# Last three batches of a quantised dense stage: another order on VectorE, the clip of the last rows in their copy from PSUM, and matmuls on ones ahead of the last transposes

**Profiler page.** The page is one execution under the profiler, slowest core; times in us unless marked ns, Lnnn a source line. Parts: engine busy times, 40 slices in busy tenths (PEclk is TensorE's granted clock), DMA queues, the critical chain, the costliest instruction groups (busy, mean ns, idle before and its releaser), DMA issues.

```text
span 428.2 us, 6178 instructions
## 1 busy us (share of the span) xinstructions
PE 388.3 (91%) x2070; PEld 318.1 (74%) x2070; DVE 263.9 (62%) x508; ACT 205.6 (48%) x510; POOL 181.2 (42%) x187
## 2 busy tenths in 40 slices
PE   0899799888899999999998899999999999999941
PEld 0668598457788887888887788888788888888830
DVE  1565854556534447633367458768687778858875
ACT  3366173553422334244567566656655566556111
POOL 0684973844911100048234324343646465454310
PEclk9999989999999999999999999999999999999975
DMA  7999841405254699799984848393837649320201
GB/s 280 395 319 332 298 132 73 171 0 142 95 175 131 193 339 378 258 256 321 357 259 121 188 133 196 93 230 94 195 89 205 167 152 230 92 61 20 78 26 49
DMA packets 43120, 78.41 MB, mean 183 GB/s; under 512 B 4304, under 2 KB 29008, under 8 KB 41424
## 3 DMA queue, kind: packets, MB, share of 16 engines
q1 hardware_dynamic: 41824, 75.78, 58.5%
q10 hardware_dynamic: 1264, 2.23, 1.5%
HBM read 45.48 MB, written 29.36 MB: 175 GB/s over the span
## 4 chain that ended last, share of the span: by engine, by line
PE 76%; DVE 8%; DMA 4%; ACT 4%; POOL 4%; issue 2%; SPq 1%; ACTq 0%; DVEq 0%; POOLq 0%
PE psum L87 14%; PE psum L88 14%; PE psum L89 14%; PE psum L1453 5%; PE psum L1480 4%; PE psum L1482 4%; PE psum L1481 4%; DMA q_t<-q_scratch 3%; PE psum L1369 2%; PE psum L1368 2%; PE psum L1367 2%; PE psum L1319 2%; DMA consts_sb<-in_consts 2%; PE psum L1332 2%; POOL ffn_lo L501 1%
## 5 line engine op out<-in xcount | busy, mean ns | idle before, releaser
L506 POOL TENSOR_TENSOR probs<-probs,small_all 128x1024 f32<-128x1024 f32 x32 | 60.6, 1894 | 83.1 <-DVE small_all L1041 83.1
L687 ACT ACTIVATE probs<-psum,small_all 128x256 f32<-128x256 f32 x128 | 59.2, 484 | 3.2 <-DVE small_all L1034 3.2
L696 ACT CAST p_t<-psum 128x512 fp32r<-128x512 f32 x64 | 34.4, 591 | 38.8 <-PE psum L1453 38.7
L1053 DVE TENSOR_TENSOR o_t<-psum,o_t 96x512 fp32r<-96x512 f32 x32 | 22.0, 686 | 41.9 <-ACT o_t L703 41.7
L963 DVE SCALAR_TENSOR_TENSOR stage<-psum,stage 128x512 fp32r<-128x512 f32 x24 | 16.6, 691 | 42.9 <-ACT stage L656 42.9
L1034 DVE TENSOR_REDUCE small_all<-psum 128x4 f32<-128x1024 f32 x32 | 38.8, 1214 | 3.9 <-PE psum L89 3.2
L1046 DVE TENSOR_TENSOR p_t<-psum,p_t 128x512 fp32r<-128x512 f32 x64 | 40.9, 679 | 0.0
L87 PE MATMUL psum<-hid_hi,q_hi 128*128 128x512 f32 x96 | 38.0, 396 | 1.7 <-DVE stage_v L956 1.7
L87 PE MATMUL psum<-k_t,q_t 96*128 96x256 f32 x128 | 37.6, 294 | 1.3 <-DMA q_t<-q_scratch 1.3
L656 ACT ACTIVATE stage<-psum 128x512 fp32r<-128x512 f32 x24 | 14.4, 598 | 50.3 <-PE psum L89 48.1
L89 PE MATMUL psum<-hid_hi,q_lo 128*128 128x512 f32 x96 | 37.5, 390 | 0.0
(11 more groups left out here) (174 smaller groups left out, 992.8 us busy)
## 6 DMA issues: line engine op xcount, KB each, us to landing
q_t<-q_scratch SPq DMA_DIRECT2D x8, 1536.0 KB, 12.1
q_scratch<-stage SPq DMA_DIRECT2D x24, 384.0 KB, 6.5
v_scratch<-stage_v SPq DMA_DIRECT2D x16, 384.0 KB, 3.2
k_t<-k_scratch SPq DMA_DIRECT2D x8, 768.0 KB, 6.1
val<-v_scratch SPq DMA_DIRECT2D x8, 768.0 KB, 4.5
k_scratch<-stage SPq DMA_DIRECT2D x12, 384.0 KB, 3.0
q_raw<-in_w_q SPq DMA_DIRECT2D x6, 512.0 KB, 8.2
q_scratch<-stage SPq DMA_DIRECT2D x24, 128.0 KB, 6.8
```

The lines of the kernel that those rows point to most:

```text
L506: nc.gpsimd.tensor_tensor(probs[j % 3][:], probs[j % 3][:], rinv[j % 2][:].unsqueeze(2).to_broadcast([P, G, 2 * P]), ALU.mult)\
L687: ins = nc.scalar.activation(probs[j % 3][:, h, :], scores(j)[:, h, :], ACT.Exp, bias=neg_max[j % 2][:, h:h + 1], accum_out=rsum[j % 2][:, ...
L696: nc.scalar.copy(p_t[j % 2][:, HI, c, :], bank(PT_BANK[c])).then_inc(pt_hi, 1)
```

**Starting point.**

| | before |
|---|---|
| time of three runs, us | 430.05 (429.28 to 431.65) |
| profiled execution, us | 429.95 |
| span of its trace, us | 428.2 |
| busy: TensorE, VectorE, ScalarE, GpSimd | 91%, 62%, 48%, 42% |
| granted TensorE clock, 408.0 to 412.7 us | 1.00 |
| 412.7 to 415.0 us | 0.55 |
| 415.0 to 420.0 us | 0.50 |
| TensorE's last merge matmul (L1501) starts, ends | 410.20, 410.48 |
| transposes of batch 6 (L1513) take | 0.40 |
| bias of batch 6 (L1114) takes | 0.68 |
| residual of batch 7 (L1074) starts | 411.52 |
| guard against zero (L1016) of batch 7 to the next start | 0.20 |
| integers of batch 7 (L1098) end | 416.70 |
| dense scaling of batch 7 (L1105) starts | 420.63 |
| ScalarE's copy of batch 7's transposes (L710) takes | 0.58 |
| GpSimd's clip in the loop (L532) takes | 0.61 |
| last quantisation (L1135) starts | 423.44 |
| last VectorE instruction (L1141) ends | 425.63 |

**Computes.**

```python
def _fake_quant(x, bits, axis):
    bound = float(2 ** (bits - 1) - 1)
    absmax = jnp.max(jnp.abs(x), axis=axis, keepdims=True)
    scale = absmax / bound
    scale = jnp.where(scale == 0.0, 1.0, scale)
    return jnp.round(jnp.clip(x / scale, -bound, bound)) * scale
...
x = x + _L1_xattn_ref(_layernorm(x), ctx_4096, Wq, Wk, Wv, Wo)   # out @ Wo.T
h = _layernorm(x)
y = fake_quant(h, 8, -1) @ fake_quant(kernel, 8, 0)
y = y + fake_quant(bias, 16, -1)
x = x + fake_quant(y, 8, -1)
```

**Change tried.** VectorE's order after the loop is another one: the bias of batch 6 ahead of the output of batch 5, and the output of batch 6 behind the scales of batch 7, its clip on GpSimd. The integers of batch 7 are rounded without a clip, and the copy of their transposes from PSUM, now on VectorE, clips them. A scale's division and its guard against zero are one operation instead of two, in all batches. The bias of the last three batches is added by another form of instruction. On TensorE, half of the third part of the last merge goes behind the dense product of batch 6, and 15 float32 matmuls of 128 by 128 ones, into a bank that nothing reads any more, stand between the last merge and the last transposes.

```diff
+TINY = 2.0 ** -126
...
+                def last_clip(b):
+                    pool.wait_ge(rounded, 2)
+                    nc.gpsimd.tensor_scalar(yout[b % 2][:], yout[b % 2][:], MAGIC + BOUND8, MAGIC - BOUND8,
+                                            ALU.min, ALU.max).then_inc(clipped, 1)
...
-                for b in (B - 2, B - 1):
-                    dense_root(b)
-                    dense_scale(b)
+                dense_root(B - 2)
+                dense_scale(B - 2)
+                dense_root(B - 1)
+                dense_scale(B - 1)
+                last_clip(B - 2)
...
                 out_whole(B - 3)
-                quantised(B - 1)
                 out_rounded(B - 2)
...
-                    st.done(nc.vector.tensor_scalar(one[0], one[0], 1.0 / bound, None, ALU.mult))
-                    st.settle()
-                    st.done(nc.vector.scalar_tensor_tensor(one[1], one[0], 0.0, one[0], ALU.is_equal, ALU.add))
+                    st.done(nc.vector.tensor_scalar(one[1], one[0], 1.0 / bound, TINY, ALU.mult, ALU.max))
...
+                def last_quantised(b):
+                    v.wait_ge(f_scale, b + 1)
+                    fs.done(nc.vector.tensor_scalar(work[:], work[:], small[b % 2][:, 2:3], MAGIC, ALU.mult, ALU.add))
+                    fs.settle()
+                    v.wait_ge(xqt_mm, b)
+                    nc.vector.tensor_scalar(xq[:], work[:], MAGIC, None, ALU.subtract).then_inc(xq_done, 1)
+
+                def late_turned(b):
+
+                    v.wait_ge(xqt_mm, b + 1)
+                    nc.vector.tensor_scalar(xq_t[:].rearrange("p k t -> p (k t)"), bank(turn_bank(b)).bitcast(BF16)[:, 0:D],
+                                            BOUND8, -BOUND8, ALU.min, ALU.max).then_inc(xqt_out, 1)
...
-                    fs.done(nc.vector.tensor_tensor(yout[b % 2][:], yout[b % 2][:], bias_q[:], ALU.add))
+                    fs.done(nc.vector.scalar_tensor_tensor(yout[b % 2][:], yout[b % 2][:], 1.0, bias_q[:],
+                                                           ALU.mult, ALU.add))
...
                 dense_scaled(B - 2)
                 late_clip(B - 3)
+                late_biased(B - 2)
                 late_out(B - 3)
-                late_biased(B - 2)
                 last_residual(B - 1)
                 dense_centred(B - 1)
                 dense_scale(B - 1)
-                quantise_in(B - 1)
+                last_quantised(B - 1)
+                late_turned(B - 1)
                 late_scale(B - 2)
-                late_clip(B - 2)
-                late_out(B - 2)
                 dense_scaled(B - 1)
                 late_biased(B - 1)
                 late_scale(B - 1)
+                late_out(B - 2)
                 last_out(B - 1)
...
+                def keep_running(count):
+
+                    for n in range(count):
+                        nc.tensor.matmul(bank(GN_BANK, P), k_ones[:], k_ones[:], start=True, stop=True)
...
-                    for c, n in order:
+                    for c, n in order[start:end]:
...
                 dense_transpose(B - 2, HEADS - 1)
-                last_merge(B - 1, 2)
+                last_merge(B - 1, 2, 0, 3)
                 dense(B - 2, HEADS - 1)
+                last_merge(B - 1, 2, 3, 6)
                 last_merge(B - 1, 3)
+                keep_running(15)
                 dense_transpose(B - 1, HEADS - 1)
                 dense(B - 1, HEADS - 1)
```

**Predicted.** TensorE bounds the kernel up to the last merge, then one chain mostly on VectorE; its steps start the last quantisation near 420.0 instead of 423.4 us, 3.4 us saved, giving 426.6 us, range 425.3 to 428.0.

**Outcome.** Run time went down by 0.9%.

The changed kernel took 426.04 us (median of six runs, 425.32 to 427.83), the kernel before 430.03 us in the six runs beside them: ratio 0.991, 95% interval 0.9884 to 0.9936. The span of the profiled execution fell from 428.2 to 424.3 us.

What follows compares the result with a forecast made beforehand.

Steps and rivals of the forecast that it cites:

- The sum: End of the kernel: last quantisation starts near 420.0 instead of 423.4 us, 3.4 us saved.
- Earlier residual of batch 7: After the last merge on VectorE: residual of batch 7 starts about 1.7 us sooner, at 409.85 us.
- Fewer operations up to the integers of batch 7: VectorE, batch 7: a small scale operation (0.20 us) and the separate clip (0.46 us) go; integers ready near 414.4 us.
- The matmuls on ones: TensorE ahead of the last transposes: 30 records take 3.6 us, end near 413.9 us, and the clock should stay high.
- the danger that the prediction named: TensorE: the 15 matmuls take 0.8 us each, hold transposes until 422.3; time about 434 us; chance of any slowdown 0.04.
- The price of a fallen clock: TensorE, last transposes and dense product: if only the clock falls, about 1 us of the gain is lost.
- the clock's term: TensorE, batch 7: at high clock transposes and dense product take 0.4 and 1.04 us rather than 0.61 and 1.89.
- The copy from PSUM on VectorE: VectorE, batch 7's transposes: the copy takes 0.6 to 0.7 us, little more than ScalarE's 0.58.
- GpSimd's price: Output of batch 6 (0.75 us), after batch 7's dense scaling: may also wait for GpSimd's clip (0.61 us) and ScalarE.

**Why the prediction was right.**

**The main cause is the order on VectorE and TensorE behind the loop: two places where VectorE had waited or worked ahead of the chain were taken out of it.** With the merge whole ahead of the dense product of batch 6 again, and the bias of batch 6 behind the output of batch 5 (and 22 matmuls on ones, so that the clock stays up), the kernel took 428.18 us instead of 426.04; the residual of batch 7 started 1.68 us later, counted from the last merge matmul, and the last quantisation 1.50 us later. With the output of batch 6 put back ahead of the dense scaling of batch 7 it took 429.58 us: VectorE stood 2.34 us in a wait for that output's steps on ScalarE and GpSimd, and the last quantisation started 1.87 us later. The kernel before took 430.03 us beside the changed one, and 430.32 beside these. The interval of the ratio to the kernel before is 0.9884 to 0.9936 for the changed kernel, 0.9923 to 0.9975 for the first of the two and 0.9938 to 0.9991 for the second, so the times alone only just set the second apart, and the sizes are the traces'.

**The sum.** Forecast was 3.4 us saved. In the traces the last quantisation started 13.24 us after the last merge matmul started, and starts 9.80 us after it now: 3.44 us. Of these, 1.68 us were gained up to the residual of batch 7, 0.67 from there to the end of the integers and 1.88 from there to the dense scaling (3.93 to 2.05 us); 0.79 were given back between the dense scaling and the last quantisation (2.81 to 3.60). The measured time fell by 3.99 us (430.03 to 426.04; by the interval 2.8 to 5.0 us). The traces put 0.46 us of their difference ahead of that matmul, which starts at 409.74 instead of 410.20 us. Over all six profiled kernels it started anywhere from 409.59 to 411.25 us, whether a scale had two operations or one, so those 0.46 us are not put down to the change; no run tells what part of them the shorter scale in the loop has.

**Earlier residual of batch 7, forecast 1.7 us.** The trace has 1.68 us from the merge: nine matmuls fewer ahead of the dense product, and the bias in VectorE's wait for ScalarE, which fell from 0.79 to 0.19 us. This step held.

**Fewer operations up to the integers of batch 7, forecast 0.66 us.** A scale's two small operations became one, and the separate clip went. From the residual's start to the integers' end it is 4.51 us (409.38 to 413.89), and was 5.18 us (411.52 to 416.70): 0.67 us. This step held too; its size was read from the two traces and not undone by itself.

**The matmuls on ones, forecast to end near 413.9 and to keep the clock up.** They ended at 413.37 us, 3.51 us for 30 records, and the transposes and the product ran at a granted clock of 1.00. So the danger that the prediction named, that each of them takes 0.8 us and holds up the transposes, did not come. The price of a fallen clock was forecast at about 1 us; without these matmuls VectorE's dense scaling started 1.07 us later, but the last quantisation only 0.61 us later, as the bias of batch 7 then ran clear of GpSimd's clip. That kernel took 427.96 us (ratio 0.990 to 0.996, which overlaps the changed kernel's interval).

**What the prediction had not seen is that the clock's term has no size of its own.** It gave about 1 us for it and did not say that this holds in the new order alone. With 26 such matmuls added to the kernel before, and nothing else, the product ended 1.06 us sooner after the merge, but VectorE was at batch 6 until the same moment: the last quantisation started 13.25 us after the merge, where it had been 13.24, and the kernel took 430.12 us against 430.32 (ratio 0.9992, 0.9969 to 1.0015). The product sets the dense scaling only once the output of batch 6 is out of the way. Then, from the end of the integers to the dense scaling, the changed kernel without these matmuls took 3.11 us where the kernel before took 3.93, and with them 2.05, and VectorE's scales of batch 6 and the product end within 0.16 us of each other. The prices of the parts, undone one at a time, therefore don't add up to the whole. The price of the output put back is also not what its move gained: that stretch took 4.90 us with it, longer than the 3.93 of the kernel before, since the scales of batch 6 started 0.83 us after the end of the integers, behind the copy from PSUM on VectorE, and in the kernel before 0.09 us ahead of it.

**Two sizes were off, in opposite directions.** The copy from PSUM on VectorE was set at 0.6 to 0.7 us and took 0.42. The bias of batch 7 was not thought to be touched, and took 1.15 us instead of 0.69 beside GpSimd's clip. The prediction had looked for GpSimd's price elsewhere, in a wait of the output of batch 6. That wait did not come: ScalarE's last step ended at 418.08 and VectorE came to the output at 418.89. It came, at 0.15 us, in the kernel with the merge whole ahead of the dense product and the bias of batch 6 behind the output of batch 5, where the clip was the slower of the two. Counted from the merge, the dense scaling was forecast at 6.5 us and started at 6.20, and from there to the last quantisation the forecast had 3.3 us and the trace 3.60. That the end came out at the forecast 9.8 us is luck in that: two errors of 0.3 us cancelled.

**What to carry to other kernels.**

Where one engine serves two tiles of work at the end of a kernel, put ahead what the longer chain waits for, and move the finished tile's steps into that engine's waits; a wait for other engines that stands in program order ahead of the critical tile delays it: here a wait of 2.34 us and the step behind it put off the critical tile's next step by 2.86 us and the last quantisation by 1.87. Before paying for a faster producer, such as a TensorE kept at its high clock, look at what its consumer does when the product is ready: in the old order matmuls on ones gave nothing, in the new one leaving them out put off the last quantisation by 0.61 us. When two kernels differ by some tenths of a per cent, count from a common instruction close to the change, since the stretch ahead moved by up to 1.7 us between these kernels.

**What the runs showed of the hardware.**

VectorE's addition of the bias (two inputs in SBUF) and GpSimd's clip of a tile in SBUF slow each other when they start together. In the changed kernel both started at 416.72 us, the clip took 0.61 us and the addition 1.15; in the kernel with the merge whole ahead of the dense product of batch 6 and the bias of batch 6 behind the output of batch 5 both started at 419.93 us, the addition took 0.69 us and the clip 1.17. Without the matmuls on ones the addition started after the clip and took 0.69, and the dense scaling, which reads PSUM, took its 0.75 us beside the clip. In these two traces it is one or the other that pays, by about half a microsecond (0.46 and 0.56 us).

The Trainium skill says, in "SBUF — State Buffer", section "Who interferes with whom", that a VectorE instruction with two SBUF inputs contends with a GpSimd instruction that reads SBUF, and that the order of issue decides which of them blocks. The traces agree on the contention: 1.15 and 0.61 us, 0.69 and 1.17 us, where both inputs are in SBUF. On the order of issue no run here decides: the two records start in the same hundredth of a microsecond both times, and once VectorE paid and once GpSimd.

The granted clock outlasted the start of idle time in both traces in which TensorE stood idle here, and not by the same amount. In the kernel before TensorE idled from 410.48 us on, and the mean clock of 412.7 to 415.0 us was 0.55; without the matmuls on ones it idled from 411.03 us on, and the clock was 1.00 up to 415.0 and 0.50 from there, just as the transposes began. The same transposes took 0.40 us at the higher level and 0.61 us at the lower one, the dense product 1.04 us (in the kernel with the output of batch 6 ahead) and 1.89 us. The Trainium skill, in "TensorE: Matmul & The Clock Gate", section "What's actually happening", gives an idle array 1.2 GHz; the 0.50 of both traces, which is that level, agrees once the clock has fallen.
